# Swin block and grapher on one core: products of zeros ahead of the first tokens, and the last chunk's MLP cut by columns

### Which function is being tuned?

```python
# x: [4, 24, 64, 64] f32; everything is f32
def _L0(x):                       # shifted-window attention and a gated convolution
    xs = roll(layernorm(x, over channels), (-4, -4))
    q, k, v = qkv(window_partition(xs, 8))            # 3 heads of 8, 64 tokens in a window
    attn = softmax(q * scale @ k.T + bias + mask)
    x = x + roll(window_reverse(proj(attn @ v)), (4, 4))
    y = layernorm(x)
    y = dwconv3x3(conv1x1(y, pin_w))                  # 126 channels
    y = gelu(y[:, :63]) * y[:, 63:]
    return x + conv1x1(y, pout_w)

def _L1(x):                       # grapher, then MLP
    h = bn(conv1x1(x, w1, b1))
    xj = max(0, h - h rolled by every even shift along H or W)
    h = gelu(bn(conv1x1(concat([h, xj]), wg, bg)))
    h = bn(conv1x1(h, w2, b2)) + x
    return conv1x1(gelu(conv1x1(h, wf1, bf1)), wf2, bf2)   # 24 -> 96 -> 24

out = _L1(_L0(x))
```

### What was edited?

Ahead of the first transposes TensorE makes 16 products of a zeroed 128x128 block (`diff[:, 0, 0]`, zeroed by VectorE) into bank 2; two more stand behind those transposes and two behind the first chunk's values. For the last chunk, `mlp_in(7)` is one call again and stands ahead of `mlp_out(6)`; its gelu, its output product, its addition and its stores are cut in two by columns (256 of 512) instead of by rows, and the output product goes to banks 0 and 1. `first_product(6)` and `first_product(7)` exchange banks 3 and 2, and so do the results of chunks 1 and 2. VectorE makes `nearest(6)` ahead of `add_shortcut(4)` and `nearest(7)` ahead of `finish(3)`; GpSimd issues the copies of `xj` of chunks 6 and 7 both ahead of the stores of chunk 3.

```diff
--- before.py
+++ after.py
@@ -161,6 +161,7 @@
         queries_zeroed, values_zeroed, value_ones, consts_ready, filled = (
             sem(n) for n in ("queries_zeroed", "values_zeroed", "value_ones", "consts_ready", "filled"))
         identities_ready, rpb_ready = sem("identities_ready"), sem("rpb_ready")
+        diff_zeroed = sem("diff_zeroed")
         positions_ready, one_ready = sem("positions_ready"), sem("one_ready")
         first_k_made, first_q_made, first_keys, first_queries = (
             sem(n) for n in ("first_k_made", "first_q_made", "first_keys", "first_queries"))
@@ -291,14 +292,18 @@
         def x_of(c):
             return x1[:, c // 4, 8 * (c % 4):8 * (c % 4) + 8].rearrange("p r w -> p (r w)")
 
-        def result_of(c, j, h):
+        def result_of(c, j, h, cols=slice(0, CH)):
             b, n = 2 * (c // 4) + j, 4 * h + c % 4
             rows = 64 * h + 32 * j
-            return out_rows[C * b:C * b + C, n * CH:(n + 1) * CH], yo[rows:rows + C, c % 2, :]
-
-        def store_last(queue, j, h):
-            queue.wait_ge(yo_ready, NCH + h)
-            queue.dma_start(*result_of(NCH - 1, j, h)).then_inc(last_stored[j], 16)
+            return out_rows[C * b:C * b + C, n * CH + cols.start:n * CH + cols.stop], yo[rows:rows + C, c % 2, cols]
+
+
+        LAST = (slice(0, CH // 2), slice(CH // 2, CH))
+
+        def store_last(queue, j, q):
+            queue.wait_ge(yo_ready, NCH + q)
+            for h in range(2):
+                queue.dma_start(*result_of(NCH - 1, j, h, LAST[q])).then_inc(last_stored[j], 16)
 
 
         OUT_AT = {16 * (n // 4) + 10 + 2 * (n % 4): n for n in range(NCH - 2)}
@@ -319,7 +324,7 @@
             return 4 if n < 4 else 2 if n < NCH - 1 else 1
 
         def first_bank(n):
-            return 5 if n < 4 else 3 if n < NCH - 1 else 2
+            return 5 if n < 4 else 2 if n == NCH - 2 else 3
 
         def graph_bank(c):
             return 6 if c < 4 else 0
@@ -329,7 +334,7 @@
 
 
         def result_bank(c):
-            return (4, 3, 2, 3)[c] if c < 4 else 3
+            return (4, 2, 3, 3)[c] if c < 4 else 3
 
         def gates_before_out(n):
             return 16 * (n // 4) + 10 + 2 * (n % 4)
@@ -435,7 +440,7 @@
             store_last(sp, 0, 1)
             for par in range(2):
                 sp.wait_ge(stored[par], 16 * B * (NCH // 2 - par))
-                sp.wait_ge(last_stored[par], 32)
+                sp.wait_ge(last_stored[par], 64)
 
 
         @block.gpsimd
@@ -555,8 +560,11 @@
                 place_xj(pool, c, 1)
             for c in range(NCH - 1):
 
-                if c in (1, 3, 4):
-                    place_xj(pool, 5 if c == 1 else c + 3, 1)
+                if c == 1:
+                    place_xj(pool, 5, 1)
+                if c == 3:
+                    place_xj(pool, 6, 1)
+                    place_xj(pool, 7, 1)
                 pool.wait_ge(yo_ready, c + 1)
                 for j in range(2):
                     for h in range(2):
@@ -716,10 +724,20 @@
                                 project(m - 1)
                     mix(m, l)
 
+            def idle(count):
+
+                for _ in range(count):
+                    mm(bank(2, 128), zeros, zeros, start=True, stop=True)
+
+            zeros = diff[:, 0, 0].rearrange("p w n -> p (w n)")
+            pe.wait_ge(diff_zeroed, 1)
+            idle(16)
             pe.wait_ge(first_in, 16)
             turn_xhat(0)
+            idle(2)
             first_qk()
             make_v(0, 5)
+            idle(2)
             scores(0, 0)
 
             pe.wait_ge(first_queries, 2)
@@ -753,8 +771,8 @@
             def first_product(n):
 
                 pe.wait_ge(x2_ready, n + 1)
-                if n < NCH - 1:
-                    wait(pe, h_doubled, n)
+                if n != NCH - 2:
+                    wait(pe, h_doubled, min(n, NCH - 2))
                 mm(bank(first_bank(n)), wt("w1"), x_of(n), start=True, stop=True).then_inc(w1_made, 1)
 
             def grapher_in_first(c):
@@ -785,13 +803,13 @@
             def grapher_out(c):
                 wait(pe, x3_ready, c)
                 if c == 4:
-                    pe.wait_ge(yo_ready, 3)
+                    pe.wait_ge(yo_ready, 2)
                 pe.wait_ge(gg_ready, c + 1)
                 for a in range(2):
                     l = mm(bank(w2_bank(c))[own_rows(a)], wt("w2"), gg[:, c % 2, a, :], start=True, stop=True)
                 l.then_inc(w2_made, 1)
 
-            def mlp_in(c, slots=range(B)):
+            def mlp_in(c):
 
                 pe.wait_ge(x3_ready, c + 1)
                 if c == 0:
@@ -799,27 +817,35 @@
                     pe.wait_ge(x3_ready, 4)
                 if c == 1:
                     pe.wait_ge(yo_ready, 1)
-                wait(pe, gf_ready, 2 * (c - 1) + slots[-1] // 2 + 1)
-                for b in slots:
+                wait(pe, gf_ready, 2 * c)
+                for b in range(B):
                     rows = slice(32 * b, 32 * b + 32)
                     l = mm(bank(4 + b)[0:F4], wt("wf1")[rows], x_of(c)[rows], start=True, stop=True)
                 l.then_inc(wf1_made, 1)
 
-            def mlp_out(c, halves=(0, 1)):
+            def mlp_out(c):
 
                 if c == 0:
                     pe.wait_ge(gf_ready, 2)
                 elif c < 3:
                     pe.wait_ge(h_doubled, NCH - 2 + c)
                 else:
-                    pe.wait_ge(yo_ready, c - 1 if c == 3 else c)
-                for h in halves:
-                    pe.wait_ge(gf_ready, 2 * c + h + 1)
-                    for b in (2 * h, 2 * h + 1):
-                        l = mm(bank(result_bank(c))[32 * b:32 * b + 32], wt("wf2"), gf[:, c % 2, b, :],
+                    pe.wait_ge(yo_ready, c)
+                for b in range(B):
+                    if b % 2 == 0:
+                        pe.wait_ge(gf_ready, 2 * c + b // 2 + 1)
+                    l = mm(bank(result_bank(c))[32 * b:32 * b + 32], wt("wf2"), gf[:, c % 2, b, :],
+                           start=True, stop=True)
+                l.then_inc(wf2_made, 1)
+
+            def mlp_last():
+
+                for q in range(2):
+                    pe.wait_ge(gf_ready, 2 * NCH - 1 + q)
+                    for b in range(B):
+                        l = mm(bank(graph_bank(NCH - 1) + q)[32 * b:32 * b + 32, LAST[q]], wt("wf2"), gf[:, 1, b, LAST[q]],
                                start=True, stop=True)
-                    if h or c == NCH - 1:
-                        l.then_inc(wf2_made, 1)
+                    l.then_inc(wf2_made, 1)
 
 
             pe.wait_ge(folded, 1)
@@ -874,11 +900,9 @@
                 mlp_in(c)
 
             grapher_out(7)
-            mlp_out(6, (0,))
-            mlp_in(7, range(2))
-            mlp_in(7, range(2, B))
-            mlp_out(6, (1,))
-            mlp_out(7)
+            mlp_in(7)
+            mlp_out(6)
+            mlp_last()
 
         @block.scalar
         def _(act):
@@ -1017,11 +1041,19 @@
             def gelu_f(c, half):
                 if c == 0 and half == 0:
                     act.wait_ge(shift_ready, 1)
-                act.wait_ge(wf1_made, c + 1 + (half if c == NCH - 1 else 0))
+                act.wait_ge(wf1_made, c + 1)
                 wait(act, wf2_made, c - 1)
                 a(gf[:, c % 2, 2 * half:2 * half + 2, :],
                   psum[0:F4, 2048 + 1024 * half:2048 + 1024 * half + 1024].rearrange("p (b n) -> p b n", b=2),
                   ACT.Gelu, bias=col(BF, F4)).then_inc(gf_ready, 1)
+
+            def gelu_last():
+                c = NCH - 1
+                act.wait_ge(wf1_made, c + 1)
+                act.wait_ge(wf2_made, c - 1)
+                for cols in LAST:
+                    a(gf[:, c % 2, :, cols], psum[0:F4, 2048:4096].rearrange("p (b n) -> p b n", b=B)[:, :, cols],
+                      ACT.Gelu, bias=col(BF, F4)).then_inc(gf_ready, 1)
 
             act.wait_ge(folded, 1)
             square(1, 6)
@@ -1057,8 +1089,11 @@
             for c in range(4, NCH):
                 if c + 1 < NCH:
                     gelu_g(c + 1)
-                gelu_f(c, 0)
-                gelu_f(c, 1)
+                if c + 1 < NCH:
+                    gelu_f(c, 0)
+                    gelu_f(c, 1)
+                else:
+                    gelu_last()
             store_last(act, 1, 1)
 
 
@@ -1191,6 +1226,7 @@
                         l = v.tensor_scalar(dst, src, own, None, ALU.mult)
                 l.then_inc(first_keys, 1)
 
+            v.memset(diff[:, 0, 0], 0.0).then_inc(diff_zeroed, 1)
             centre(0, 0)
             variance(0, 0)
             first_normalise()
@@ -1305,11 +1341,16 @@
                 dve.wait_ge(w1_made, c + 1)
                 v.scalar_tensor_tensor(x_of(c), bank(w2_bank(c)), col(S2), x_of(c), ALU.mult, ALU.add).then_inc(x3_ready, 1)
 
-            def finish(c, rows=slice(0, 128), part=0):
-
-                dve.wait_ge(wf2_made, c + 1 + part)
+            def finish(c):
+
+                dve.wait_ge(wf2_made, c + 1)
```

(15 more changed lines are left out.)

### Where does the old version spend its time?

The page is one execution under the profiler, slowest core; times in us unless marked ns, Lnnn a source line. Parts: engine busy times, 40 slices in busy tenths (PEclk is TensorE's granted clock), DMA queues, the critical chain, the costliest instruction groups (busy, mean ns, idle before and its releaser), DMA issues.

```text
span 270.4 us, 5008 instructions
## 1 busy us (share of the span) xinstructions
PE 246.9 (91%) x1830; PEld 150.1 (56%) x1830; DVE 183.2 (68%) x378; ACT 163.8 (61%) x241; POOL 131.3 (49%) x149
## 2 busy tenths in 40 slices
PE   0777999999999999999999999999999999998892
PEld 0555978789697896978877544334432233221110
DVE  3787677768688686785787564457796436686723
ACT  4679969687796776968614533443444355566761
POOL 8881925117767477642197998203231000208722
PEclk9999999999999999999999999999999999999999
DMA  6901000020020277302671278266012000104312
GB/s 214 237 4 29 2 5 0 2 59 31 21 69 4 56 255 298 95 2 58 262 282 46 56 299 262 54 262 262 0 29 59 2 1 0 29 0 102 90 44 58
DMA packets 11325, 24.62 MB, mean 91 GB/s; under 512 B 6425, under 2 KB 8097, under 8 KB 10438
## 3 DMA queue, kind: packets, MB, share of 16 engines
q1 hardware_dynamic: 8898, 21.91, 24.0%
q0 software_dynamic: 1280, 1.97, 3.2%
q10 hardware_dynamic: 1124, 0.44, 0.7%
HBM read 18.41 MB, written 3.15 MB: 80 GB/s over the span
## 4 chain that ended last, share of the span: by engine, by line
PE 66%; DVE 20%; DMA 4%; ACT 4%; issue 3%; POOL 1%; DVEq 1%; SPq 1%
PE psum L629 11%; PE psum L742 9%; PE psum L638 9%; PE psum L743 9%; PE psum L658 5%; DVE mx L1118 5%; DVE diff L1120 5%; PE psum L750 3%; PE psum L591 3%; PE psum L758 2%; PE psum L675 2%; PE psum L819 2%; DMA stb<-xj 2%; PE psum L582 2%; PE psum L781 2%
## 5 line engine op out<-in xcount | busy, mean ns | idle before, releaser
L1118 DVE TENSOR_REDUCE mx<-psum 128x6 f32<-128x384 f32 x64 | 35.4, 553 | 26.1 <-PE psum L629 25.9
L629 PE MATMUL psum<-kmv,stq 128*128 128x192 f32 x256 | 46.9, 326 | 0.0
L1232 DVE TENSOR_TENSOR gated<-psum,gel 64x512 f32<-64x512 f32 x32 | 22.1, 693 | 30.9 <-ACT gel L1009 30.5
L629 PEld LDWEIGHTS psum<-kmv,stq 128*128 128x128 f32 x256 | 40.8, 190 | 0.0
L1009 ACT ACTIVATE gel<-psum 64x512 f32<-64x512 f32 x32 | 18.9, 590 | 35.6 <-PE psum L743 33.3
L482 POOL TENSOR_TENSOR rstd<-var,power 128x16 f32<-128x16 f32 x7 | 20.5, 2924 | 37.1 <-DVE var L1100 35.7
L951 ACT ACTIVATE pt<-psum 128x768 f32<-128x768 f32 x32 | 25.9, 810 | 18.7 <-PE psum L638 18.5
L1120 DVE TENSOR_TENSOR diff<-psum,mx 128x384 f32<-128x384 f32 x64 | 35.7, 558 | 2.2
L742 PE MATMUL psum<-sta,pk 108*128 108x512 f32 x64 | 34.0, 612 | 0.0
L658 PEld LDWEIGHTS psum<-val,pt 128*64 128x64 f32 x768 | 25.0, 137 | 13.9 <-issue 12.2
L743 PE MATMUL psum<-stb,pk 108*128 108x512 f32 x64 | 32.7, 592 | 0.0
(11 more groups left out here) (114 smaller groups left out, 384.5 us busy)
## 6 DMA issues: line engine op xcount, KB each, us to landing
sta<-scratch SPq DMA_DIRECT2D x12, 576.0 KB
stb<-scratch SPq DMA_DIRECT2D x12, 576.0 KB
xtok<-xt SPq DMA_DIRECT2D x8, 192.0 KB, 3.4
xin<-xw SPq DMA_DIRECT2D x8, 192.0 KB, 5.3
out<-yo POOLq DMA_DIRECT2D x28, 48.0 KB, 1.9
x<-x1s SPq DMA_DIRECT2D x24, 48.0 KB
pk<-pack SPq DMA_DIRECT2D x1, 714.5 KB, 6.8
scratch<-ytok SPq DMA_DIRECT2D x3, 192.0 KB, 2.2
```

Of the source, the lines that this page charges most:

```text
L629: l = mm(s[:, NH * WT * p:NH * WT * (p + 1)], stq[:, m % 2, p, 2 * pair + w, :], kmv[:, m % 2, p, 2 * pair + w].rearrange("k h n -> k (h n ...
L1118: v.tensor_reduce(mx[:, slot, w, :], groups, AX.X, ALU.max).then_inc(max_ready, 1)
L1232: v.tensor_tensor(gated[64 * (b % 2):64 * (b % 2) + 64, c * CH:(c + 1) * CH], bank(conv_bank(u))[64:128], gel[:, u % 4, :], ALU.mult).then ...
```

### How fast was the old version?

| | |
|---|---|
| median of 3 runs | 275.45 us |
| lowest and highest | 272.15 and 275.74 us |
| the profiled execution: time, span | 272.34 us, 270.4 us |
| busy: PE, DVE, ACT, POOL | 91%, 68%, 61%, 49% of the span |
| chain that ended last, by engine | PE 66%, DVE 20%, DMA 4%, ACT 4%, issue 3% |

### What happened to the run time?

New time over old: 0.988, so faster.

| | before | after |
|---|---|---|
| median of six executions | 274.55 us | 270.61 us |
| lowest and highest | 272.15 and 275.74 us | 270.20 and 271.48 us |
| the profiled execution: time, span | 272.34 us, 270.4 us | 271.48 us, 269.5 us |
| mean granted clock | 0.998 | 0.989 |

The ratio is 0.988, with a 95% interval of 0.984 to 0.992: 1.2% faster. The profiled execution of after is the slowest of its six, and that of before is among the fast ones; so the two spans differ by 0.9 us where the medians differ by 3.9.

A forecast was written before the change was run, and what follows sets the result against it. The serial start, where every engine waits for the first chunk, and the serial end were taken to bound the time. Gains of 1.5 + 0.3 + 1.1 = 2.9 us from 272.3 gave about 269.5; predicted 269.6 us, range 268.2 to 272.8.

The forecast's parts named there:

- 1.5 us at the start: Start: zeros raise TensorE's clock earlier, 0.46 on transposes, 0.43 on first keys, plus the wait behind the values; about 1.5 us.
- 0.3 in the middle: Middle: copying chunk 7's xj and adding chunk 5's shortcut earlier remove two waits of 0.1 to 0.2 us: 0.3.
- 1.1 at the end: End: mlp_in(7) earlier 0.45, additions by columns about 1.1, twice as many stores give back 0.4: net 1.1 us.
- the idea that the zeros also remove the slower executions: Zeros would remove the upper of 272.2 and 275.5 us; if the upper level stays, 272.5 us.
- sixteen products would just fit ahead of the transposes: Start: 16 zero products last about 7 us, from about 0.7 to 7.6, hardly delaying the transposes at 7.50.
- The wait: Start: VectorE's six scalings of keys, 2.6 us, release the scores; the wait behind the values also moves the first maximum.
- the sum counted one, 0.43 us: Start: gain on the first keys at the higher clock, 0.43 us, beside 0.46 on the transposes.
- Two levels: Whole kernel: the runs before lie at 272.2 and at 275.5 us.
- the reason given: Slower executions: a rise of the clock that comes later in some executions would explain the pair 272.2 and 275.5 us.
- The 0.4 us set against it for twice as many stores: End: twice as many stores give back 0.4 us of the gain there.
- slow starts that might stay: Start: if the upper level stays, 272.5 us; zeros not lifting the clock is part of the slower case, 276.5 us.

### Why was the prediction right, and where it was not?

The forecast was 269.6 us, range 268.2 to 272.8; measured were 270.61. It rested on three gains: 1.5 us at the start, 0.3 in the middle and 1.1 at the end, taken from 272.3 us, and on the idea that the zeros also remove the slower executions.

**The main cause is the zeros ahead of the first transposes: they let TensorE reach its 2.4 GHz level before the first real product.** The zeros alone took the kernel from 273.39 to 270.26 us, as far as the whole change (ratio 0.989, 0.984 to 0.993, against 0.988). All the rest without the zeros took 272.96 us (ratio 0.9985, 0.9947 to 1.0023). With four products instead of sixteen, which leave the first transposes at 1.06 us, it was 273.12 us; with the sixteen ahead alone and none behind, 270.37.

**The start.** The size held: four transposes fell from 1.06 to 0.61 us, and the first maximum moved from 14.92 to 13.40 us, for which 1.5 us were forecast. With the zeros alone the lead had grown to 1.9 us by the first convolution (149.63 to 147.74) and to 2.2 us of span; where between it grew was not followed. That sixteen products would just fit ahead of the transposes also held: they took 5.2 us in one execution and 6.6 in another, of the 6.5 us that there were (1.04 to 7.5). The wait was named wrongly. VectorE's scaling of the keys was to release the scores. Before, the first scores followed the values on TensorE without a wait. The largest part of the gain is in the first four key and query products, of which the sum counted one, 0.43 us: in the chain of waits all four took 3.8 us before (9.43 to 13.21) and 2.0 after (8.99 to 10.98). A part of it is lost again: with the zeros ahead alone, TensorE waits 0.63 us for ScalarE's scaled queries before the first scores, and with four more products behind it fills that time and starts the scores no sooner (12.49 and 12.48 us).

**The slower executions.** Two levels were read from three times, 272.2 and 275.5. More executions show a spread, 272.0 to 275.9 us, and no pair; but the reason given fits the one slower execution with a profile. In it (274.11 us, no zeros) TensorE reached the high level some 4 us later than in one of 272.34 us: the first scores took 2.82 and not 1.49 us, and the first maximum came 1.33 us later. The kernels with at least sixteen zeros stay in 270.0 to 271.5 us, those with four or none spread over 2.8 to 3.9 us. That is why the median fell by 3.1 us with the zeros alone, where the lowest execution fell by 1.9 (272.01 to 270.15). Whether the slowest executions, near 275.5 us, are made of the same thing alone is not shown; none was profiled.

**The middle.** Forecast was 0.3 us, with the 0.94 us wait for chunk 6's copies staying, since GpSimd issues its copies behind the stores of chunk 2. GpSimd's place in time did not move, but the wait (0.86 us with the zeros alone) shrank to 0.49 us where SyncE issued its copies 1.1 us earlier (the second at 246.09 against 247.15 us, in two kernels with zeros and the same start). The product behind starts 0.35 us earlier (249.36 against 249.71): the size was right, the place wrong. It is not there in every execution: in the profile of all the rest without the zeros the wait is 0.96 us. There SyncE's second issue took 1.26 and not 0.71 us; whether that is why was not tried.

**The end.** This term, 1.1 us, failed: it was worth nothing, since it shortened a step that does not end the kernel. First, 0.45 us were to come from `mlp_in(7)` no longer standing behind half of `mlp_out(6)`. It waits for ScalarE's gelu of chunk 6 instead, which must empty banks 6 and 7 first (idle 1.31 us, ended by the gelu); before, the first half of it needed only banks 4 and 5. It starts 0.34 us earlier than with the zeros alone (259.14 against 259.48), all of it from the middle. Second, the additions by columns did bring the last one forward, 1.4 us with the middle's share (263.67 against 265.07 us), and the spans are equal at 268.2 us. The 0.4 us set against it for twice as many stores had no row behind it, and it isn't what took the gain. What closes last is GpSimd, which issues the stores of chunk 6 and then its DRAIN, the instruction with which each engine closes: it ends at 267.93 us with the last chunk by columns and at 268.01 us without, and the span ends 0.23 us behind it. TensorE had closed at 263.2 and 263.9 us, SyncE at 267.1 and 267.6. GpSimd's stores of chunk 6 hang on the addition of chunk 6, which moved by 0.31 us (261.63 to 261.32), and of these the longer DRAIN (4.29 against 4.06 us) took 0.23. In the kernel before it is the same: GpSimd's DRAIN ends at 270.16 us, SyncE's at 269.64. Moving two stores from SyncE to ScalarE, which ended SyncE's issues 0.7 us earlier, fits: 270.30 us against 270.11, with GpSimd's DRAIN ending at 268.09 us. What would follow if the stores of chunk 6 came earlier or from another engine was not tried.

**The fall of the clock.** Not foreseen: in the profiled execution of after, the slowest of six, the granted clock fell to 0.50 from 21 to 24 us, behind a stretch in which TensorE was busy for only 0.26 of 2 us (14 to 16 us), and took back 1.3 of the 1.5 us. With nine more products in the gaps ahead of that place the clock stayed at 1.00 in the profile, and all six executions took 270.04 to 270.36 us; six more with two stores moved as well took 270.21 to 270.39. But the kernel with the zeros alone has the same gaps, and its profile shows no fall, and of the 18 executions with zeros and open gaps only two are above 271 us; so the gaps as its cause are likely, not shown. The Trainium skill, page "TensorE: Matmul & The Clock Gate", section "HAM oscillation — how this bites in real kernels", describes falls behind TensorE's waits for a DMA of some 3 to 5 us in every tile. The execution with the fall agrees in that it comes behind waits; none of them is as long (the longest there is 1.74 us), and the same waits without a fall in another profile leave the rule open here.

So the total lies within the range, but for partly the wrong reason. The forecast was 1.0 us too low: the zeros gave 1.9 to 2.2 us in a good execution where 1.5 were forecast, and the 1.4 us expected from middle and end were not there. The wide range, made for slow starts that might stay, covered that.

### What carries over to other kernels?

If TensorE has nothing to do for the first microseconds while a load and a norm run, give it products of no use until just before the first real one: enough to last (four took 2.1 us and brought nothing, sixteen took 5.2 to 6.6 us and brought 3.1 of 273.4), and judge by the median and the spread of several executions, since one profile can show a gain of 0.9 us where there are 3 to 4. At the end of a kernel, ask which engine closes last before shortening the last compute step: here it was GpSimd behind stores of an earlier chunk, in every profile, and 1.4 us gained on the last addition were worth nothing. A wait that the profile puts down to an engine that closed long before is another's.

### What did the runs show of the hardware?

- The granted clock in the windows reads 1.00 over the first 13 us of before, although transposes there take 1.06 us and later ones 0.60; only the durations show the low level at the start. Later falls are shown (0.50 to 0.51 from 21 to 24 us).
- The same products in the same order reach the high level at different times in different executions, about 13 and about 17 us, which alone moves the first maximum by 1.33 us.
- GpSimd's closing DRAIN took 4.05 to 4.06 us in the four kernels with the end of before and 4.28 to 4.44 us in the four with the end of after. In all eight traces it ended 2.1 to 2.4 us behind the last packet of GpSimd's own stores and 0.23 us ahead of the span's end, with all other engines closed at least 0.39 us earlier. With the last chunk's stores issued earlier, GpSimd's last packet ended 1.24 us behind its last issue and not 1.06, and 1.59 us with the stores shared between two queues; that they delay each other fits and was not tried.
